# Latent cross attention: loads, clearing and weight folding put in another place and order

## The diff under test

The tiles that are loaded or cleared ahead are now made by a new class, `ContextAhead`, ahead of both stages and live through both. `latent_projections` gets a block for POOL that clears, and its SP loop, now written out, calls `load_batch` of batch r in each of rounds 0 to 2, right behind the issue of the next round's rows. Only the padding of `raw`, `xTr` and `mask8` and the ones column of `vlat` are set, not the whole tiles. The mask gets a semaphore of its own. In `latent_cross_attention` the bias copies come ahead of the gain, PE's first pair of matmuls waits for these alone and the second for "gained"; ACT makes `wh`, `whh`, `bh` in step "SE" of chunk 2 of batch 0, DVE makes `wl` and `wls` ahead of step "Y" of chunk 3 of batch 0, and PE waits for "wls" in step "K" of chunk 0 of batch 0. The rest of the function is moved one indentation to the left, which is not shown.

```diff
+class ContextAhead:
...
+    def clear(self, pool):
+        nc.gpsimd.memset(self.raw[:, :, NKT - 1, :], 0.0)
+        nc.gpsimd.memset(self.xTr[:, :, self.S2:], 0.0)
+        nc.gpsimd.memset(self.mask8[:, :, self.S2:], 0).then_inc(sem("zeroed"), 1)
+        nc.gpsimd.memset(self.zero[:], 0.0)
+        nc.gpsimd.memset(self.eps[:], LN_EPS)
+        nc.gpsimd.memset(self.even[:], 1.0 / self.DC)
+        nc.gpsimd.memset(self.bwide[:], 0.0)
+        nc.gpsimd.memset(self.qblk[:], 0.0)
+        nc.gpsimd.memset(self.vlat[:, :, :, 128:129], 1.0)
+        nc.gpsimd.memset(self.augk[:, :, 0:NKT * KEYS], 1.0)
+        nc.gpsimd.memset(self.augk[:, :, NKT * KEYS:], 0.0)
+        nc.gpsimd.memset(self.negmax[:, :, 0:64], 0.0)
+        nc.gpsimd.memset(self.negmax[:, :, 64:65], 1.0).then_inc(sem("set"), 1)
+        pool.wait_ge(sem("set"), 1)
+        nc.gpsimd.memset(self.augk[0:64, :, NKT * KEYS:], 1.0).then_inc(sem("set"), 1)
+        pool.wait_ge(sem("set"), 2)
...
+    def load_mask(self, sp, n, t):
+        if not (isinstance(n, int) and n < 1):
+            sp.wait_ge(self.m.sem("mask_in"), n * 16)
+            wait_apart(sp)
+        sp.dma_start(self.mask8[:, t, 0:self.S2], self.mask[bass.ds(n, 1), :].rearrange("o k -> (o k)").partition_broadcast(128)).then_inc(self.m.sem("mask_in"), 16)
+    def load_batch(self, sp, n):
+        if n == 0:
+            sp.wait_ge(self.m.sem("zeroed"), 1)
+            self.load_const(sp)
+            for c in range(4):
+                self.load_xT(sp, c, 0)
+        for c in range(4):
+            self.load_raw(sp, c, n, n)
+        self.load_mask(sp, n, n)
 -def latent_projections(nc, consts, x, ln_g, ln_b, qn_g, kn_g, WqT, WlkvT, qT, klT, vl):
+def latent_projections(nc, consts, x, ln_g, ln_b, qn_g, kn_g, WqT, WlkvT, qT, klT, vl, ahead):
...
                     load(b, r + 1)
+                    if b.number == 1:
+                        ahead.load_batch(sp, r)
...
-            with sp.Fori(0, R - 1) as r:
-                in_turn(work, streams, r, True)
-            in_turn(work, streams, R - 1, False)
+            for r in range(R):
+                in_turn(work, streams, r, r < R - 1)
...
+        @block.gpsimd
+        def _(pool):
+            ahead.clear(pool)
 def latent_cross_attention(nc, ctx, m, ahead, ctx_x, qT, klT, vl, oT):
...
     @block.sync
-            (constants, wait for "zeroed", raw and xT of batch 0, mask)
+        load_queries(0, 0)
             sp.wait_ge(sem("wf"), 1)
             (seven DMAs wf to wk)
             for n in (1, 2):
-                for c in range(4):
-                    load_raw(c, n, n)
-                load_small(n, n)
+            load_queries(n, n)
...
     @block.gpsimd
-            (all the memsets)
             if kind == "Q":
-                    pool.wait_ge(sem("small_in"), 80 * (n + 1))
+                pool.wait_ge(sem("mask_in"), 16 * (n + 1))
+                wait_apart(pool)
+                pool.wait_ge(sem("queries_in"), 64 * (n + 1))
     @block.scalar
             nc.scalar.activation(wls[64:96, :], zero[64:96, 0:256], ACT.Copy).then_inc(sem("cleared"), 1)
-            act.wait_ge(sem("wk_in"), 16 * 7)
-            nc.scalar.activation(wh[:], wk[:, 0, :], ACT.Copy)
-            nc.scalar.activation(whh[:], wk[:, 1, :], ACT.Copy)
-            nc.scalar.activation(bh[64:67, :], wk[64:67, 2, :], ACT.Copy).then_inc(sem("wh"), 1)
...
             if kind == "SE":
+                if early(n, 1) and c == 2:
+                    act.wait_ge(sem("wk_in"), 16 * 7)
+                    (the three copies that stood above)
     @block.tensor
-            pe.wait_ge(sem("const_in"), 64)
             pe.wait_ge(sem("wide"), 1)
             (first pair of matmuls)
+        pe.wait_ge(sem("gained"), 1)
             (second pair)
-            pe.wait_ge(sem("wls"), 1)
...
             if kind == "K":
+                if early(n, 1) and c == 0:
+                    pe.wait_ge(sem("wls"), 1)
     @block.vector
             for h in range(2):
-                v.tensor_scalar(wf[0:H, h, :], w_raw[:, h, :], gcol[:, h:h + 1], None, ALU.mult)
                 i = v.tensor_copy(bwide[:, h, H:H + 1], bcol[:, h:h + 1])
             i.then_inc(sem("wide"), 1)
+        for h in range(2):
+            i = v.tensor_scalar(wf[0:H, h, :], w_raw[:, h, :], gcol[:, h:h + 1], None, ALU.mult)
+        i.then_inc(sem("gained"), 1)
             (wait for bias_ps, subtract, copy, raise "wf")
+        def split_weights():
             (wait for "wh" and "cleared", make wl and wls)
...
             if kind == "Y":
+                if early(n, 1) and c == 3:
+                    split_weights()
```

More of the change, by code:

```diff
@@ L369, in _, with latent_cross_attention @@
                 b.chain.leave(R, PER)
[L374 to L379, removed]
+def latent_cross_attention(nc, ctx, m, ahead, ctx_x, qT, klT, vl, oT):
     NB, S2, DC = ctx_x.shape
@@ L393, in latent_cross_attention @@
     STEADY = 12
[L394 to L462, removed]
[7 rows of a table removed]
[L471 to L522, removed]
-            if chain:
[L524 to L535, removed]
-        def tiles(c):
-            t0, nt = CHUNKS[c]
-            return t0, nt, t0 * KEYS, nt * KEYS
-        block = ctx.enter_context(nc.Block())
-        @block.sync
-        def _(sp):
-            sp.dma_start(ident[:], consts["ident"]).then_inc(sem("const_in"), 16)
-            sp.dma_start(w_raw[:], WkvT.rearrange("(h p) n -> p h n", p=H)).then_inc(sem("const_in"), 16)
-            sp.dma_start(gcol[:], g).then_inc(sem("const_in"), 16)
-            sp.dma_start(bcol[:], b).then_inc(sem("const_in"), 16)
-            def load_raw(c, n, t):
@@ new lines, in latent_cross_attention @@
+    sem = m.sem
+    ident = ahead.ident
+    raw = ahead.raw
+    xTr = ahead.xTr
+    xh = m.sbuf("xh", [128, PAD], F32R)
+    xl = m.sbuf("xl", [128, PAD], F32R)
+    xhl = m.sbuf("xhl", [128, PAD], F32R)
+    xhs = m.sbuf("xhs", [96, PAD], F32R)
+    stats = m.sbuf("stats", [128, NKT, 6])
+    moments = m.sbuf("moments", [128, NKT, 2])
+    lnv = m.sbuf("lnv", [128, NKT])
+    nlr = m.sbuf("nlr", [128, DEEP, NKT])
+    sig = m.sbuf("sig", [128, NKT, 96], F32R)
+    eps = ahead.eps
+    w_raw = ahead.w_raw
@@ new lines, in latent_cross_attention @@
+    gcol = ahead.gcol
+    bcol = ahead.bcol
+    bwide = ahead.bwide
+    even = ahead.even
+    zero = ahead.zero
+    wf = m.sbuf("wf", [H + 1, 2, 512])
+    wk = m.sbuf("wk", [128, 3, 256])
+    wh = m.sbuf("wh", [128, 256], F32R)
+    wl = m.sbuf("wl", [128, 256], F32R)
+    whh = m.sbuf("whh", [128, 256], F32R)
+    wls = m.sbuf("wls", [96, 256], F32R)
+    bh = m.sbuf("bh", [128, 256], F32R)
+    ksb = m.sbuf("ksb", [128, 2, 4, 256])
+    ksq = m.sbuf("ksq", [128, 4, 256])
+    kss = m.sbuf("kss", [128, 2, 16])
@@ new lines, in latent_cross_attention, with there, schedule, one @@
+    while len(FILLS) % len(ring):
+        FILLS.append(None)
+    PLACE = {f[0]: n for n, f in enumerate(FILLS) if f}
+    def there(n):
+        return not isinstance(n, int) or 0 <= n < NB
+    def schedule(engine_step, loop_engine, chain=None, per_round=0):
+        def one(n, s):
+            for kind, c in ROUNDS:
+                if kind in OF_B:
+                    if there(n):
+                        engine_step(kind, c, n, s % 6)
+                elif kind in OF_LAST:
+                    if there(n - 1):
+                        engine_step(kind, c, n - 1, (s + 5) % 6)
+                elif kind in OF_NEXT:
+                    if there(n + 2):
+                        engine_step(OF_NEXT[kind], c, n + 2, (s + 2) % 6)
+                elif there(n + 1):
+                    engine_step(kind, c, n + 1, (s + 1) % 6)
+        for n in (-2, -1, 0):
+            one(n, n + 6)
+        turns = (NB - 5) // STEADY
+        with loop_engine.Fori(0, turns) as i:
+            if chain:
+                chain.enter(i, per_round)
+            for k in range(STEADY):
+                one(i * STEADY + (1 + k), 1 + k)
+        if chain:
+            chain.leave(turns, per_round)
+        for n in range(1 + turns * STEADY, NB + 1):
+            one(n, n)
@@ L903, in _ @@
[L903 to L916 removed]
+                    pool.wait_ge(sem("k_ps"), nth(n - 1, 8, 2 * c + 1))
@@ L1008, in quantizing_scales @@
+        schedule(step, dve, chain, 25 * STEADY)
 def quantizing_scales(nc, chain, am, sc_, s_out, w_mean):
```

889 lines of the change are left out of this document (480 added, 409 removed), and 14 rows, old and new, of the table ROUNDS.

## The program it belongs to

```python
xn = layernorm(ctx, ln_x_g, ln_x_b)              # 1601 x 192
ln = layernorm(latents, ln_l_g, ln_l_b)          # 64 x 256, latents = layernorm(x)
q  = ln @ Wq.T
kv = concat([xn @ Wkv.T, ln @ Wlkv.T])           # 1665 keys
qn = rmsnorm(q, qn_g) / 8 ; kn = rmsnorm(k, kn_g)
attn = softmax(where(mask, qn @ kn.T, -max))     # per head
x  = x + (attn @ v) @ Wo.T + bo
```

## The kernel as it stood

| | us |
|---|---|
| median of 3 runs (3584.31 to 3587.82) | 3585.74 |
| the profiled execution's own time | 3592.71 |
| its span, first to last instruction | 3590.9 |
| `latent_projections` in it, to the first instruction of the next stage | 0 to 168.05 |

### Profiler output for the unedited kernel

One profiled execution on the slowest core, in us unless ns is written; L12 is line 12 of the kernel. 1 busy time (PEld: TensorE's weight loads), 2 busy tenths in 40 slices (PEclk: granted clock), 3 DMA queues, 4 the chain that ended last, 5 costly groups with the idle time before them and its releaser, 6 DMA issues. The chain is left out here.

```text
span 3590.9 us, 103850 instructions
## 1 busy us (share of the span) xinstructions
PE 2949.3 (82%) x36990; PEld 2536.2 (71%) x36990; DVE 2525.7 (70%) x7510; ACT 1940.9 (54%) x4178; POOL 581.8 (16%) x721
## 2 busy tenths in 40 slices
PE   4439999999999996666637999999999999944298
PEld 3328999989999985444426888888888888733176
DVE  5558899989899892676746777778778777556311
ACT  1126777767777763323314667677677676622121
POOL 0133333333333230000021000000000000000123
PEclk8659999999999998767758999999999999966599
DMA  1132333333333222000011211111111112041570
GB/s 62 50 90 75 85 84 86 82 86 82 86 85 88 81 55 73 12 21 15 18 39 35 52 42 44 48 42 50 42 42 50 45 39 52 9 137 47 175 204 16
DMA packets 248622, 227.03 MB, mean 63 GB/s; under 512 B 82372, under 2 KB 241381, under 8 KB 247984
## 3 DMA queue, kind: packets, MB, share of 16 engines
q1 hardware_dynamic: 234784, 208.81, 21.2%
q0 software_dynamic: 13328, 11.56, 1.1%
HBM read 187.00 MB, written 33.42 MB: 61 GB/s over the span
## 5 line engine op out<-in xcount | busy, mean ns | idle before, releaser
L2034 DVE CUSTOM_DVE_ANT_0 xb_junk<-xb_ring,xb_mbias 128x372 bf16<-128x372 f32 (+2 forms) x1024 | 542.0, 572 | 193.3 <-PE xb_ring L1941 189.4
L1872 ACT ACTIVATE xb_P<-xb_sc 124x1024 f32<-124x1024 f32 (+1 forms) x416 | 405.1, 1022 | 215.7 <-PE xb_sc L1964 215.7
L879 PE MATMUL xa_acc<-xa_raw,xa_P 124*128 124x193 f32 x1664 | 315.6, 330 | 7.0 <-ACT xa_P L754 6.4
L1912 PE MATMUL xb_ring<-xb_whi,xb_xst 128*124 128x256 f32 (+1 forms) x1248 | 306.2, 296 | 6.2 <-issue 4.2
L1912 PE MATMUL xb_ring<-xb_xst,xb_whi 128*128 128x372 f32 (+2 forms) x768 | 261.5, 368 | 41.9 <-DVE xb_xst L2013 35.4
L1964 PE MATMUL xb_sc<-xb_qs,xb_kf 32*124 32x128 f32 x6656 | 280.5, 272 | 0.1
L879 PEld LDWEIGHTS xa_acc<-xa_raw,xa_P 124*128 124x128 f32 x1664 | 266.4, 189 | 18.4 <-ACT xa_P L754 12.0
L1941 PE MATMUL xb_ring<-xb_khi,xb_qhi 32*128 32x372 f32 (+2 forms) x1024 | 273.7, 439 | 4.8 <-DVE xb_maxes L2034 2.0
L1964 PEld LDWEIGHTS xb_sc<-xb_qs,xb_kf 32*124 32x124 f32 x6656 | 257.6, 182 | 0.3 <-issue 0.2
L1981 PE MATMUL xb_acc<-xb_P,xb_val 124*17 124x64 f32 x13312 | 243.8, 220 | 1.8 <-ACT xb_P L1872 1.2
L1912 PEld LDWEIGHTS xb_ring<-xb_whi,xb_xst 128*124 128x124 f32 (+1 forms) x1248 | 219.7, 185 | 32.5 <-issue 18.8
(11 more groups left out here) (432 smaller groups left out, 7744.7 us busy)
## 6 DMA issues: line engine op xcount, KB each, us to landing
xa_raw<-in_ctx SPq DMA_DIRECT2D x64, 279.0 KB
ex_w<-in_W SPq DMA_DIRECT2D x16, 1024.0 KB, 11.2
xa_raw<-in_ctx SPq DMA_DIRECT2D x32, 372.0 KB
xa_xTr<-in_ctxT SPq DMA_DIRECT2D x64, 186.0 KB
xb_raw<-in_ctxT SPq DMA_DIRECT2D x64, 186.0 KB, 2.9
xa_xTr<-in_ctxT SPq DMA_DIRECT2D x32, 248.0 KB, 2.7
xb_raw<-in_ctxT SPq DMA_DIRECT2D x32, 248.0 KB
xa_mask<-in_mask SPq DMA_DIRECT2D x32, 200.1 KB
```

Of the source, the lines that this page charges most:

```text
L879: i = nc.tensor.matmul(acc[:, o, :], w, raw[0:KEYS, t3, t, :], start=t == 0 and o == 0, stop=t == NKT - 1, skip_group_check=True)
L1872: nc.scalar.activation(P[0:w, pbuf(t, p), :].rearrange("p (r n) -> p r n", r=4), sc[0:w, :, half], ACT.Exp).then_inc(sem("exped"), 1)
L1912: i = nc.tensor.matmul(out, l, r, start=k == 0, stop=k == 4)
L2034: v.tensor_tensor_reduce(out=junk[:, k, 0:w], in0=ring[f % 3][:, 0:w], in1=mbias[:, p, k0:k0 + w], scale=1.0, scalar=-3.0e38, op0=ALU.add, ...
```

## Measured

The edit saved 1.0% of the run time.

| | before | after |
|---|---|---|
| median of the runs of this comparison, us | 3586.78 (4 runs, 3584.31 to 3589.82) | 3551.18 (4 runs, 3543.3 to 3554.16) |
| the profiled execution's own time, us | 3592.71 | 3551.2 |
| its span, us | 3590.9 | 3549.4 |

The ratio of the times, after to before, is 0.9897, with a 95% interval of [0.9879, 0.9915]: the kernel is 35.6 us faster by these medians (30.5 to 43.4 by the interval) and 41.5 us by the two profiled executions. The forecast was a gain of 44.2 us and 3541.5 us; the range held the result, and the forecast gain lies a little beyond the interval.

What follows compares the result with a forecast made beforehand. No engine was taken to bound the second stage's head, but a chain of waits on clears, loads and folded weights. Gains of 37.2 (head) and 7.0 (batch 1), 44.2 us, from 3585.74 gave 3541.5; range 3533 to 3557.

Steps and rivals of the forecast that it cites:

- Clearing and loads at cost 0: First stage: POOL's clears (5.6 us) and SP's loads fit in idle time, so it still ends at 168.05.
- The head: Second stage's start to first key matmul: "Y" at 176.2, key matmul at 190.5 instead of 227.7, 37.2 us gained.
- the sum: Gains added up: 37.2 at the second stage's head plus 7.0 at batch 1, 44.2 us.
- rival 2: Second stage's head: POOL holds DVE's products through the query step, 6 us later, 3547.5; chance 0.10.
- The pause of batch 1: Second stage: ACT's 9.58 us wait for `xTr` of batch 1 goes, gaining 7.0 us, bounds 0 and 9.6.
- Rival 1: Batch 1 of the second stage: another wait replaces the pause, only 37.2 us gained, 3548.5; chance 0.16.
- Rivals 4 and 5: 4: first stage ends later by what the second gains, 3585, chance 0.03; 5: clock rises sooner, 3535, chance 0.07.
- Rival 3: First stage: loads delay SP's stores and ACT's copy of v, 3585 or more, say 3600; chance 0.04.
- the step from the sum to the median: Whole kernel: the 44.2 us gain taken off the median of the runs before, giving 3541.5.
- the anchor: Whole kernel: the median before the change, 3585.74 us, from which the forecast gain was subtracted.

Runs made afterwards that it cites:

- the experiment with the old split: Changed kernel, but ACT's weight copies and DVE's split stand ahead of the rounds, as before the change; 3556.4 us, ratio 0.9902.
- nothing loaded ahead: Changed kernel, but SP issues all loads in the second stage; early clears and new order of fold and split kept; 3579.82 us, ratio 0.9969.

## Afterwards

### Why the prediction was right, and what failed

**Clearing and loads at cost 0: right.** Forecast end of the first stage 168.05, measured 167.7 (165.4 to 167.7 in four traces, 165.7 to 168.1 in three of the kernel before); clears over at 6.9 (forecast before 9.72); SP free at 41.7 (forecast 43.7); no new wait of ACT. Whether the clears need both, the shorter list and the new place, was not tried.

**The head: right, with two small misses that cancel in part, which is luck.** Fold ready and "Y" at 176.69 (forecast 176.2). The split took 2.15 us (187.64 to 189.79) where the sum has 3.26 from the kernel before, which is the mis-sized term. In that trace POOL worked beside it:

```profile
213.94 1.53 POOL L655 TENSOR_SCALAR xa_augk<-xa_mask 1x1612 bf16<-1x1612 uint8 x1 [0.16 <-POOL xa_klTr L652]
```

DVE's first subtraction took 1.13 us there, and 0.42 with POOL idle in the experiment with the old split, where it follows ACT's copies just as directly. The key matmul stands at 189.93 (forecast 190.5), 37.8 us earlier in place of 37.2. The product rows decide rival 2: beside six casts of POOL both products took 1.53 us, so they were not held until POOL paused. With POOL idle (nothing loaded ahead) they took 0.87, so the casts cost 0.66 us, about one cast. The Trainium skill, SBUF — State Buffer, section "Who interferes with whom", says of DVE's two-port modes that whichever engine issues first has the shared port pair for the whole instruction and the other blocks; the row after the change agrees with it, though no run here shows which mode the products used. The 11.27 us beside back-to-back clears are longer than that rule gives, for the clear that was running had 3.5 us left at 172.32:

```profile
169.47 6.37 POOL L628 MEMSET xa_raw<- 128x7527 f32 x1
```

What makes a row of clears hold a product when a row of casts doesn't was not tried.

**The pause of batch 1: right.** Forecast 7.0 us; the sum of squares came 44.4 us earlier, 6.6 more than the key matmul. Rival 1 fell: no other wait took its place. Rivals 4 and 5 fell too: the third stage starts 43.7 us earlier, which is no more than the sum without a gain by the clock, and the window behind the first key matmul has the clock of before, 0.71.

**Rival 3: right that it doesn't bite, and its threshold held.** By the prediction the first round's loads may hold SP until 67.6 us (19.60 + 48). With three batches in it SP was free at 78.16 and ACT's copy was 11.7 us late, so the slack ended at about 66.5. What was too low is the 5 to 6 us expected of that experiment: they were priced at the rate of a batch alone, and batches back to back went slower.

**What failed: the step from the sum to the median.** To the start of the third stage the sum was met: 43.7 us between the first two traces, and 43.4 between the means of three traces before (1395.5) and four after (1352.1). Traces of one kernel differ there by 5 us before and 3.6 after, so it is not known more closely than that. The prediction took it that all later stages only shift. Over the same traces the second cross attention grew from a mean of 1287.3 to 1290.2 us, since three of four executions took the long course of the clock. The other stages differ by less than 1 us each, so the mean span fell by 41.9 us (3589.2 to 3547.3). The other part is the anchor: the three runs shown had a median of 3585.74, which nine runs in each of two later comparisons put at 3589.91 and 3588.28. By 3589.91 less 44.2 the forecast would have been 3545.7, and with 2.9 us for the clock 3548.6, against 3552.51 measured beside it. The 4 us left are not explained; they are less than the spread of those runs (3549.21 to 3554.99).

### What to carry to other kernels

Look for a stage whose head is a chain of clears, loads and weight preparation, and for slack in the stage in front: POOL before the first DVE instruction, SP between its loads and its stores. Move all of the late loads and not only the first ones, for part of a gain in front of a late load turns into a longer wait for it. Clear only what is read without having been written: the same look at the second cross attention, together with an earlier load of its small tiles, made that stage some 17 us shorter (3531.82 us in all, against 3551.18 and 3552.51).

### What the runs showed of the hardware

- The granted clock of one kernel took either of two courses through the same work, between executions on one chip: over the same 70 us 0.89 and 682 matmuls, or 0.79 and 603, and about 3.5 us in the stage. Each of thirteen traces showed one of the two ahead of that stage (0.50 or 0.71).
- Two DVE products of 96x512 fp32 elements took 0.87 us with POOL idle and 1.53 beside POOL's casts; beside POOL's clears they took 11.27 and 3.82. A DVE subtraction of 128x256 took 0.42 us with POOL idle, and 1.13 beside a POOL instruction.
- Loads of context rows issued back to back held SP longer: 36.1 us for batches 1 and 2, which took 16.2 and 15.5 us in rounds of their own.
